# Splitting expert weights on GpSimd, moving x by tile, and sharing the normalised rows between two engines in an attention-and-experts kernel

### Which function is being tuned?

```python
# 1. attention-like adjacency, added to the normalised x
sim  = einsum(Q, K over heads) / (sqrt(32) * 4)        # per batch 512 x 512
A    = sigmoid(sim) * (sim >= the 153rd largest of its row)
A    = (A + A^T) / 2
x    = x + (1 - gamma) * layernorm(x) + gamma * A
# 2. mixture of experts on z = layernorm(x): 2048 rows, 8 experts, 2 per row
scores = softmax(z @ gate_w.T);  top 2, weights renormalised
y      = sum over the two experts of  w * (silu(z @ w1[e]) * (z @ w3[e])) @ w2[e]     # inner width 352
shared = (silu(z @ sw1) * (z @ sw3)) @ sw2                                            # inner width 704
x      = x + y + shared
```

### Which lines change?

`CTX_AT, G_AT` become 2 and 5. The normalised rows are written by VectorE (tiles 0, 1) and ScalarE (tiles 2, 3) in every batch, VectorE's two behind the first `add_y`. Of the six matrices split at the ends of batches 1 and 2, two move to batch 3; four go to GpSimd, their high halves in steps 4 and 5, their low halves one beside `join` (after `a_added`) and one behind the z halves (after `zT_done`) of batches 2 and 3. In batch 3 seven matrices go to GpSimd (six before) and five to VectorE (four before). Results and x move by tile of 128 rows, each with a semaphore of its own, and results are stored ahead of z.

```diff
-        CTX_AT, G_AT = 3, 4
+        CTX_AT, G_AT = 2, 5
-        def norm_tiles(b):
-            return ((0, 1), (2, 3)) if b == 0 else ((), tuple(range(NT)))
+        NORM_DVE, NORM_ACT = (0, 1), (2, 3)
-        SPLITS = [(1, s) for s in (7, 8, 9)] + [(2, s) for s in (7, 8, 9)] + [(3, s) for s in (0, 1, 2, 3, 4, 5, 6, 7, 8, 8)]
+        SPLITS = [(1, 4), (1, 5), (2, 4), (2, 5)] + [(3, s) for s in (0, 1, 2, 3, 4, 5, 5, 6, 6, 7, 8, 8)]
+        BESIDE_JOIN, BESIDE_Z = {2: 0, 3: 2}, {2: 1, 3: 3}
-        def on_pool(b, s):
-            return b == B - 1 and s < SC
+        def on_pool(g):
+            b, s = SPLITS[g]
+            return b < B - 1 or s < SC
-        def store_res(sp, b):
-            sp.wait_ge(sm("y_added"), NT * (b + 1))
+        def store_res(sp, b, t):
+            sp.wait_ge(sm("y_added"), NT * b + t + 1)
...
-            sp.dma_start(out[b * N:(b + 1) * N].rearrange("(t p) n -> p t n", p=P), x1[b % 2]).then_inc(sm("res_out"), 16)
+            sp.dma_start(out[rows(b, t)], x1[b % 2][:, t, :]).then_inc(sm(f"res_out{t}"), 16)
...
-                if b >= 2:
-                    sp.wait_ge(sm("res_out"), 16 * (b - 1))
-                sp.dma_start(x1[b % 2], x[b].rearrange("(t p) n -> p t n", p=P)).then_inc(sm(f"x_in{b % 2}"), 16)
+                for t in range(NT):
+                    if b >= 2:
+                        sp.wait_ge(sm(f"res_out{t}"), 16 * (b - 1))
+                    sp.dma_start(x1[b % 2][:, t, :], x[b, t * P:(t + 1) * P]).then_inc(sm(f"x_in{b % 2}"), 16)
...
             for b in range(1, B):
+                for t in range(NT):
+                    store_res(sp, b - 1, t)
                 store_z(b)
-                store_res(sp, b - 1)
...
-            def normed(b):
+            def norm_rows(b):
...
-                for t in norm_tiles(b)[0]:
-                    gp.tensor_scalar(z[:, t, :], x1[b % 2][:, t, :], sc2[:, 1, t:t + 1], sc2[:, 2, t:t + 1],
-                                     ALU.mult, ALU.add).then_inc(sm("z_done"), 1)
...
-                        normed(b)
+                        if b in BESIDE_JOIN:
+                            gp.wait_ge(sm("a_added"), NT * (b + 1))
+                            low_expert(BESIDE_JOIN[b])
+                        norm_rows(b)
+                        if b in BESIDE_Z:
+                            gp.wait_ge(sm("zT_done"), KC * (b + 1))
+                            low_expert(BESIDE_Z[b])
...
-                for t in norm_tiles(b)[1]:
+                for t in NORM_ACT:
...
-                dve.wait_ge(sm(f"x_in{b % 2}"), 16 * (b // 2 + 1))
+                dve.wait_ge(sm(f"x_in{b % 2}"), 16 * NT * (b // 2 + 1))
...
+            def normed(b):
+                dve.wait_ge(sm("norm_set"), b + 1)
+                for t in NORM_DVE:
+                    dve.tensor_scalar(z[:, t, :], x1[b % 2][:, t, :], sc2[:, 1, t:t + 1], sc2[:, 2, t:t + 1],
+                                      ALU.mult, ALU.add).then_inc(sm("z_done"), 1)
...
                         add_y(b, s - SC)
+                        if s == SC and b + 1 < B:
+                            normed(b + 1)
```

More of the change, by code:

```diff
@@ L281, in counted, with rows, res_stored @@
             return before + (i + 1) * len(split_tiles(b)[1])
-        def store_res(sp, b):
-            sp.wait_ge(sm("y_added"), NT * (b + 1))
-            if b == B - 1:
+        def rows(b, t):
+            return slice(b * N + t * P, b * N + (t + 1) * P)
+        def store_res(sp, b, t):
+            sp.wait_ge(sm("y_added"), NT * b + t + 1)
+            if b == B - 1 and t == 0:
                 sp.dma_start(out[TT * P:(TT + 1) * P], x1[b % 2][:, 0, :]).then_inc(sm("spare_out"), 16)
-            sp.dma_start(out[b * N:(b + 1) * N].rearrange("(t p) n -> p t n", p=P), x1[b % 2]).then_inc(sm("res_out"), 16)
+            sp.dma_start(out[rows(b, t)], x1[b % 2][:, t, :]).then_inc(sm(f"res_out{t}"), 16)
+        def res_stored(eng, n):
+            for t in range(NT):
+                eng.wait_ge(sm(f"res_out{t}"), 16 * n)
         @block.sync
@@ L350, in _ @@
             middle = [e for e in range(E) if e not in early and at[e] >= ZT_AT]
[L351 removed]
+            res_stored(sp, B - 1)
             sp.wait_ge(sm("s_up"), SC * (B - 1))
@@ L359, in _ @@
                 load_w2(e)
-            store_res(sp, B - 1)
-            sp.wait_ge(sm("res_out"), 16 * B)
+            for t in range(NT):
+                store_res(sp, B - 1, t)
+            res_stored(sp, B)
             sp.wait_ge(sm("spare_out"), 16)
@@ L438, in low_expert @@
                 gp.wait_ge(sm("w_high"), g + 1)
-                gp.wait_ge(sm("w_scaled"), len([h for h in range(g + 1) if on_pool(*SPLITS[h])]))
+                gp.wait_ge(sm("w_scaled"), len([h for h in range(g + 1) if on_pool(h)]))
                 gp.tensor_tensor(w13_v[:, g, :, 1, :], w13_in[:, g + 1], w13_v[:, g, :, 0, :], ALU.subtract).then_inc(sm("w_low"), 1)
@@ L476, in _ @@
                 for step_at in range(STEPS):
-                    if b:
-                        for g in split_at(b - 1, step_at):
-                            if on_pool(b - 1, step_at):
+                    if b == B:
+                        for g in split_at(B - 1, step_at):
+                            if on_pool(g):
                                 low_expert(g)
@@ L518, in _ @@
             gp.wait_ge(sm("rowid_made"), 1)
-            gp.wait_ge(sm("res_out"), 16 * B)
+            res_stored(gp, B)
             gp.wait_ge(sm("spare_out"), 16)
@@ L613, in high_expert @@
                 act.wait_ge(sm("scaled"), 2)
-                pooled = len([h for h in range(g + 1) if on_pool(*SPLITS[h])])
+                pooled = len([h for h in range(g + 1) if on_pool(h)])
                 scale = scl[:, 1, 0:1]
-                if on_pool(*SPLITS[g]):
+                if on_pool(g):
                     act.activation(w13_in[:, g + 1], w13_in[:, g + 1], ACT.Identity, scale=scale).then_inc(sm("w_scaled"), 1)
@@ L1075, in _ @@
             low_gate()
+            normed(0)
             low_z(0)
@@ L1137, in _ @@
                     for g in split_at(b, s):
-                        if not on_pool(b, s):
+                        if not on_pool(g):
                             low_expert(g)
```

9 lines of the change are left out of this document (3 added, 6 removed).

### Where does the old version spend its time?

The page is one execution under the profiler, slowest core; times in us unless marked ns, Lnnn a source line. Parts: engine busy times, 40 slices in busy tenths (PEclk is TensorE's granted clock), DMA queues, the critical chain, the costliest instruction groups (busy, mean ns, idle before and its releaser), DMA issues.

```text
span 647.6 us, 9629 instructions
## 1 busy us (share of the span) xinstructions
PE 558.4 (86%) x2796; PEld 308.6 (48%) x2797; DVE 341.6 (53%) x813; ACT 230.9 (36%) x433; POOL 219.1 (34%) x335
## 2 busy tenths in 40 slices
PE   6158996799997799939799899999999999999990
PEld 4037542244443344424354465565665665665650
DVE  2796895576886788766997323223223223223220
ACT  2781457864623364154533112122122122122110
POOL 3442413105040224003513234344344344344332
PEclk9569998799999799969979999999999999999995
DMA  7990203023001300050131625435435435434333
GB/s 263 371 384 3 81 1 134 2 93 119 1 1 65 131 0 2 0 208 12 52 128 32 212 58 81 82 65 81 81 65 81 81 65 81 81 66 80 65 37 45
DMA packets 32171, 56.46 MB, mean 87 GB/s; under 512 B 3336, under 2 KB 13832, under 8 KB 32144
## 3 DMA queue, kind: packets, MB, share of 16 engines
q0 software_dynamic: 8736, 20.45, 18.4%
q1 hardware_dynamic: 21824, 34.89, 15.4%
q10 hardware_dynamic: 1584, 0.79, 0.5%
HBM read 37.24 MB, written 18.87 MB: 87 GB/s over the span
## 4 chain that ended last, share of the span: by engine, by line
PE 59%; DVE 19%; ACT 7%; DMA 6%; issue 4%; POOL 2%; SPq 1%; POOLq 0%; ACTq 0%; DVEq 0%
PE ps L1365 21%; PE ps L1382 14%; PE ps L1270 9%; PE ps L1255 5%; DVE junk L760 3%; PE ps L1282 3%; DMA out<-room,ridx 2%; PE ps L1260 2%; PE ps L1374 2%; DVE w_sb L898 2%; DMA w_sb<-in_L_ffn_sw 2%; DVE st L858 1%; PE ps L1277 1%; ACT w_sb L604 1%; DVE arena L918 1%
## 5 line engine op out<-in xcount | busy, mean ns | idle before, releaser
L1365 PE MATMUL ps<-w_sb,room 128*128 x936 | 146.1, 312 | 2.7 <-DVE room L1054 2.7
L1365 PEld LDWEIGHTS ps<-w_sb,room 128*128 128x128 f16 x936 | 91.1, 98 | 68.9 <-issue 24.6
L1382 PE MATMUL ps<-arena,room 128*128 (+1 forms) x234 | 106.8, 593 | 0.0
L513 POOL DMA_INDIRECT out<-room,ridx x39 | 62.5, 1602 | 117.0 <-issue 97.4
L1270 PE MATMUL ps<-sw_sb,arena 128*128 128x512 f32 x192 | 93.2, 626 | 5.7 <-DVE arena L918 5.7
L680 ACT ACTIVATE room<-ps,scl 128x352 f32<-128x352 f32 x39 | 21.6, 554 | 212.7 <-PE ps L1365 212.7
L1149 DVE SCALAR_TENSOR_TENSOR room<-ps,scl,room 128x352 f32<-128x352 f32 x39 | 22.8, 584 | 132.5 <-ACT room L680 132.5
L1255 PE MATMUL ps<-arena 128*128 128x512 f16 x352 | 82.8, 389 | 2.5 <-DVE arena L918 2.5
L1158 DVE TENSOR_SCALAR room<-ps,room 128x512 f32<-128x512 f32 x39 | 29.3, 751 | 67.0 <-PE ps L1382 42.1
L1270 PEld LDWEIGHTS ps<-sw_sb,arena 128*128 128x128 f32 x192 | 34.7, 195 | 54.9 <-issue 47.8
L500 POOL DMA_INDIRECT room<-z_rows,gidx x39 | 40.9, 1048 | 55.3 <-PE ps L1282 52.7
(11 more groups left out here) (198 smaller groups left out, 717.0 us busy)
## 6 DMA issues: line engine op xcount, KB each, us to landing
w_sb<-in_L_ffn_w SPq DMA_DIRECT2D x16, 704.0 KB, 7.3
arena<-in_x SPq DMA_DIRECT2D x4, 1024.0 KB, 8.2
z_rows<-room SPq DMA_DIRECT2D x4, 1024.0 KB, 4.3
out<-arena SPq DMA_DIRECT2D x4, 1024.0 KB, 4.6
arena<-in_L_ffn_w SPq DMA_DIRECT2D x8, 512.0 KB, 4.9
w_sb<-in_L_ffn_sw SPq DMA_DIRECT2D x2, 1280.0 KB, 8.1
arena<-in_L_ffn_w SPq DMA_DIRECT2D x8, 192.0 KB, 5.7
sw_sb<-in_L_ffn_sw SPq DMA_DIRECT2D x1, 1280.0 KB, 13.0
```

Of the source, the lines that this page charges most:

```text
L513: gp.indirect_dma_start(out=out[:], out_offset=bass.IndirectOffsetOnAxis(ap=ridx[par][:], axis=0), in_=ysb[par], in_offset=None, compute_o ...
L1365: ins = pe.matmul(bank(EH + 2 * par + a)[:, 0:FI], zgT[par][:, hz, k, :], w13_v[:, bass.ds(e + E * a, 1), k, hw, :].rearrange("p a i -> p ...
L1382: ins = pe.matmul(bank(EY + par), hgT[par][0:m, c, :], w2_v[0:m, bass.ds(e, 1), c, :].rearrange("p a n -> p (a n)"), start=(c == 0), stop= ...
```

### How fast was the old version?

| | |
|---|---|
| median of 3 runs | 650.15 us (650.01 to 650.34) |
| the profiled execution | 649.52 us |
| its span, first to last instruction | 647.6 us |
| busy share of the span: PE, PEld, DVE, ACT, POOL | 86%, 48%, 53%, 36%, 34% |
| mean granted TensorE clock | 0.94 of full speed |

### What was predicted before the run?

Bound: TensorE's waits ahead of the expert loop, mostly 10.1 us before the router matmuls and 8.4 before the sims, for VectorE's z halves. -23.8 + 3.5 + 2.0 = -18.3 from 649.52 gives 631.2; with 0.63 for the median, 631.9, range 626 to 639.

### Did it help?

Run time went down by 3.3%.

The changed kernel takes 628.34 us (median of 4 runs, 627.43 to 628.5), the kernel before 650.08 beside it: a ratio of 0.9665, 95% interval 0.9648 to 0.9681. The forecast was 631.9 with a range of 626 to 639; its narrower range, 629 to 634, misses the time by 0.7. The profiled execution took 628.36 us.

What follows compares the result with a forecast made beforehand.

Steps and rivals of the forecast that it cites:

- Context one step apart, -2.0: Batch 0, last hidden rows: ScalarE's squares start 2.0 us earlier, so TensorE's 5.7 us wait ends 2.0 earlier; bounds 0, -3.6.
- z by two engines, -3.1 and +0.75: Normalised rows: TensorE's three waits for z go, 3.1 us gained; VectorE's add_y standing behind its tiles cost 0.75.
- 0.25 late, three times: VectorE's delayed add_y would make the z halves 0.25 us late at three places, +0.75.
- x and results by tile, -1.5: Batch 1: x comes 3.3 us earlier, covering two TensorE waits, 1.5 us gained; bounds 0 and -1.5.
- rival of serial pieces: SyncE's queue: pieces of x and results run one behind the other, x at T + 28.4, 666 us; chance 0.03.
- The splits leave the change of batch, -9.7 and -8.25: Batch 1 to 2: wait 8.37 to 0.15 plus clock spared, -9.7; batch 2 to 3: 12.04 becomes 3.8, -8.25.
- rival 2: Join waits out GpSimd's split, 2.86 us; the two changes of batch cost 4.9 us, giving 636.8; chance 0.18.
- The last batch pays back, +5.5: Batch 3, router matmuls to expert loop: `tokid` comes 3.5 us later, plus 2.0 of clock at the gathered rows.
- clock restored, -2.4: Batch 3, behind the router matmuls: with the clock restored the second hidden comes 2.4 us earlier.
- second matrix ahead of `tokid`, +3.25: Batch 3: two matrices instead of one ahead of `tokid`; ScalarE, VectorE and the hand-over in series cost 3.25 us.
- seventh matrix, +2.65: Batch 3, the inverts: a seventh matrix on GpSimd stretches a small VectorE instruction from 0.29 to 2.95 us.
- clock behind longer idle, +2.0: Batch 3, first gathered rows: TensorE stands some 5 to 7 us, costing 2.0 of clock; bounds 0 and 2.4.

Runs made afterwards that it cites:

- Experiment 1: Changed kernel with the sixteen expert splits put back where they stood before, all else kept: 645.35 us, ratio 0.9914.
- experiment 4: Changed kernel with the context's transposes and the product behind them back at steps 3 and 4: 630.95 us, ratio 0.9698.
- experiment 2: Changed kernel with the normalised rows of batches 1 to 3 written by ScalarE alone: 631.01 us, ratio 0.9689.
- experiment 8: Changed kernel with x and results in one transfer a batch again, z stored ahead of the result: 629.23 us, ratio 0.9694.
- experiment 6: Changed kernel with GpSimd's split at join of batches 2 and 3 started earlier, beside VectorE's attention additions: 627.65 us, ratio 0.9659.
- experiment 3: Changed kernel with x of batches 0 and 1 loaded in one transfer each instead of four: 627.81 us, ratio 0.9654.
- 12: All findings in one kernel; against the combined kernel before it, a split behind the table one step later and 28 idle products ahead of gathered rows: 618.11 us.
- experiment 7: Changed kernel with one of VectorE's two splits ahead of the token table moved behind it: 626.97 us, ratio 0.9648.
- 11: Changed kernel with last-batch splits on VectorE, four between inverts, idle TensorE products, and two of ScalarE's sums of squares later: 621.21 us, ratio 0.9538.

### Why the prediction held, and where it did not

The time fell into the range, 3.6 us below the forecast. For the profiled execution the sum was 631.2 and 628.36 came: 3.1 less in the last batch and 1.4 less in the batches ahead of it, against 1.45 more at the start and 0.2 in the expert loop. The rest is the 0.63 that the forecast added for the median, which lay on the profiled execution after the change. Point by point:

- **The bound.** Right: the two waits were the splits'. Experiment 1 brings them back and nothing else does.
- **Context one step apart, -2.0.** Measured 2.2 (experiment 4).
- **z by two engines, -3.1 and +0.75.** The first is right (experiment 2). The second is the first step that failed: "0.25 late, three times" did not come.
- **x and results by tile, -1.5.** Right in kind, too large: 1.0 in batch 1 against the kernel before, and 1.2 in batch 2 that only keep away a new wait (experiment 8), which the prediction did not see. The rival of serial pieces falls: x of batch 2 is there 9.64 us behind T (148.76 - 139.12), where the prediction had 9 and the rival 28.4. The results' pieces land 2.1 us after issue in the median. By the Trainium skill's page "SBUF — State Buffer", section "The DMA setup-cost knee", a fixed price of about 2 us stands in each transfer; the 2.1 us agree with its size, and the 9.64 show that it is not paid eight times in a row.
- **The splits leave the change of batch, -9.7 and -8.25.** Experiment 1 gives 10.5 and 7.9. Join beside GpSimd's split was costed at 0, and it is. The timelines of VectorE and GpSimd at that place:

```profile
190.51 2.48 DVE L867 TENSOR_TENSOR arena<-ps,arena 128x512 f32<-128x512 f32 x4 [0.61 <-PE ps L1232]
...
198.13 1.01 DVE L878 TENSOR_SCALAR room<-arena,sc 128x512 f32<-128x512 f32 x2 [1.13 <-POOL sc L472]
```

```profile
189.99 2.87 POOL L451 TENSOR_TENSOR w_sb<-w_sb 128x1408 f16<-128x1408 f32 x1 [5.17 <-DVE arena L861]
```

Four joins in 2.48 us beside a split of 2.87, the 0.62 each that the prediction took; rival 2 falls. Its reason (one operand from PSUM) fits experiment 6 in part: beside additions with two operands from SBUF the split waits, beside join neither does. But there the additions went unharmed, so two operands from SBUF do not decide that VectorE is the one to wait.

- **The last batch pays back, +5.5.** This is the step that failed: measured 2.43, 2.2 to 2.5 in experiments 2, 3, 4 and 6, and 0.5 in experiment 8, where neither stand cost clock. Its terms, with the last batch of the changed kernel on VectorE, GpSimd and TensorE:

```profile
301.03 2.95 DVE L1056 TENSOR_SCALAR room<-arena,r 128x128 f32<-128x128 f32 x1
...
321.43 1.67 DVE L916 SCALAR_TENSOR_TENSOR w_sb<-w_sb,scl 128x1408 f16<-128x1408 f32 x1
324.70 1.68 DVE L916 SCALAR_TENSOR_TENSOR w_sb<-w_sb,scl 128x1408 f16<-128x1408 f32 x1 [1.60 <-ACT w_sb L635]
...
326.57 0.18 DVE L1064 TENSOR_SCALAR tokid<-room 128x39 int32<-128x39 f32 x1
```

```profile
328.04 1.26 POOL L512 DMA_INDIRECT room<-z_rows,gidx  x1 [0.96 <-POOL gidx L506]
```

```profile
331.91 0.66 PE L1303 MATMUL ps<-ident,room 128*128 128x128 f32 x4 [2.27 <-DMA room<-z_rows,gidx]
332.40 5.51 PE L1291 MATMUL ps<-sw_sb,arena 128*128 128x512 f32 x12
```

The term "clock restored, -2.4" missed in the profiled execution (the second hidden comes 14.19 us behind the router matmuls against 14.93, only 0.74 earlier), and came in full in experiments 2 to 12 (12.50).

The "second matrix ahead of `tokid`, +3.25" measures 3.1: two splits 3.27 apart stand there. Taken away again it gives only 2.25, as the table then waits for TensorE's inverts (experiment 7).

The "seventh matrix, +2.65" measures 1.2 in experiment 2: the first split ahead of the table starts 56.35 us behind the router matmuls against 57.55 before, and 2.43 of that came from the clock, so 2.43 - 1.20 = 1.23; against experiment 1, with six on GpSimd, it is 1.6 (56.35 - 12.50 against 56.78 - 14.53). The stretched instruction is there (2.95 us at 301.03), but not every split costs the same.

The sum had no term for the gather, whose issue took 2.64 us before and 1.26 here: 1.2 to 1.4 gained. That goes with the start of VectorE's split, 0.06 us ahead of it instead of 0.16, which nobody aimed at.

The "clock behind longer idle, +2.0" asked for a stand of 5 to 7 us at the gathered rows; it was 2.27, with the full clock behind it in this execution and 1.7 of clock at that place in experiments 2, 3 and 6. One reason is the gather; the other is that TensorE had not "run ahead by the clock": it came to that place 66.28 us behind the router matmuls, 64.69 before and 64.32 in experiment 2 with the clock restored, as its inverts on the way wait for VectorE's (6.5 us at L1298, 5.5 before).

So `tokid` is 3.6 later in the profiled execution, next to the 3.5 forecast, but that is luck: two terms missed in opposite directions.

Two things cancel against each other beyond that: up to batch 3 the change gained 25.2 instead of 23.8, and the profiled execution of the changed kernel started 1.45 late, for which the pieces of x are not the reason (experiment 3). That batch 3 starts 23.7 us earlier, as forecast, is luck too. What stays open: with the old splits and all else changed, the last batch takes 1.7 us longer than before (73.78 against 72.06). Its GpSimd splits fall on the inverts twice, and the table waits 2.59 us for TensorE's last inverts, but no run isolates that.

### What carries over to other kernels?

Work that only has to be done some time is cheap where the engines that share it need not wait for each other: the same split cost 3.28 us in series and 1.68 with other work between. Price a step by where the wait behind it ends, not by how long it is, and put the clock into the sum for each stand of TensorE, as a price that may come or not: here stands of 4.25 to 10.07 us cost 1.5 to 2.6 us each time at the changes of batch and at the gathered rows, stands of 1.9 to 3.0 us 1.6 to 1.7 or nothing. Before explaining a microsecond between two single profiles, look at whether the same stretch differs between executions that do not differ there.

### What did the runs show of the hardware that was not expected?

- Behind a stand of TensorE of 1.89 us the granted clock was 0.65 in one profile of nine (5.30 us for the products behind it) and full in the others (3.61). Behind 2.21 to 2.96 us it was low in four of six (7.1 to 7.2 us instead of 5.5).
- Behind the 6.86 us wait in batch 0 the granted clock was 0.50 over 5 us, and over the next 5 us anything from 0.74 to 1.00, in kernels that do not differ there.
- Beside VectorE's back-to-back additions a GpSimd split took 5.06 us and the additions no longer than without it; beside VectorE's small routing instructions it took 2.85 to 2.96 and one of them took 2.2 to 2.95, where such instructions otherwise take 0.2 to 0.3.
- The issue of the first gather on GpSimd took 2.64 to 2.66 us where a VectorE split had begun 0.15 to 0.17 ahead of it (the kernel before, experiments 1, 7 and 11), and 1.26 where the split began 0.04 to 0.06 ahead or no split ran (the other ten profiles).
- One DMA issue on SyncE, the fourth load of the shared weights, took 1.5 to 1.9 us in most executions and 2.4 to 4.3 in others.
